# A two-layer graph network on eight cores: reordered stages between the engines, and step tiles of heads 1 to 3 made in pairs

### Which function is being tuned?

```python
def layer0(x, adj, a0, bias):              # only edges of type 1 occur in adj
    e0 = leaky(einsum('bid,bjd->bij', x * a0[:, 0], x))
    alpha = sigmoid(where(adj == 1, e0, -max))
    return einsum('bij,bjd->bid', alpha, x) + bias

def layer1(X, A, W, a_src, a_dst):         # 4 heads of 64 features
    Wh = (X @ W).reshape(B, N, H, F)
    e = leaky_relu(e_src[:, :, None, :] + e_dst[:, None, :, :], 0.2)
    alpha = softmax(where(A > 0, e, -1e9), axis=2)
    return elu(einsum('bijh,bjhf->bihf', alpha, Wh)).reshape(B, N, H * F)

x = layernorm(x + layer0(x, adj, ...))
x = layernorm(x + layer1(x, adj, ...))
```

### What was edited?

In the first opening, three of the four left halves of `edge` tiles that ScalarE made and the right halves of tiles 1 to 3 go to VectorE. In the second opening, VectorE makes the low part of tile 0 in one instruction, where ScalarE made a second copy and GpSimd subtracted; the sums are taken from PSUM earlier (`free_sum`). ELU's Relu and the add of x1 for the first batch, before on ScalarE and GpSimd, become one VectorE instruction for each row tile. The high part of the next x is copied by ScalarE in two halves, not by VectorE in one piece. In the closing, GpSimd's power gives way to a square root on ScalarE and a reciprocal on VectorE; head 2 is finished by ScalarE with the division as its scale; the last store is issued by ScalarE. The step tiles of heads 1 to 3 are made two at a time.

```diff
# order in the first opening, and the pieces of edge
+    FAR_BY_VECTOR = 3
+        def late_edges_of(b):
+            return LATE_EDGES if later(b) else LATE_EDGES[-1:]
...
                         squash(b, 1)
-                        for t in LATE_EDGES:
+                        for t in late_edges_of(b):
                             late_edge(b, t)
-                        far_edge(1)
-                    if later(b):
-                        late_edge(b, RT // 2)
...
                 for t in range(2, RT):
-                    high_alpha(b, t - 1)
                     if b == 0 and t == 2:
                         copy_x_low(0)
                         copy_x_low(1)
+                    high_alpha(b, t - 1)
                     if later(b) and t == 2:
-                        for late in LATE_EDGES[1:]:
+                        for late in LATE_EDGES:
                             late_edge(b, late)
                     squash(b, t)
-                    if b == 0 and t in (2, 3):
-                        for far in range(2, 5) if t == 2 else range(5, RT):
+                    if b == 0 and t in (3, 4):
+                        for far in range(FAR_BY_VECTOR + 1, 6) if t == 3 else range(6, RT):
                             far_edge(far)
...
+            def build_far(t):
+                dve.wait_ge(far_adj_in[group_of(t)], 16)
+                nc.vector.tensor_scalar(edge[:, t, HN:N], adj_cols[:, t, HN:N], 1.0, None, ALU.is_equal).then_inc(far_built, 1)
# second opening: low part of tile 0; sums; Relu of the first batch's heads
+            def low_first(b):
+                dve.wait_ge(alpha_high, b * RT + 1)
+                nc.vector.scalar_tensor_tensor(alpha_parts[:, 0, 1, :], alpha[:, 0, :], 1.0, alpha_parts[:, 0, 0, :], ALU.add, ALU.subtract
+                                               ).then_inc(first_low, 1)
...
+                    if s >= 3 and later(b):
+                        free_sum(s - 3)
+                    if b == 0 and s + 1 <= FAR_BY_VECTOR:
+                        build_far(s + 1)
                     if s + 1 < RT:
                         leak(b, s + 1)
...
-                elif part == 1:
-                    act.drain()
-                    nc.scalar.activation(heads[:, :, 0:F], heads[:, :, 0:F], ACT.Relu).then_inc(relu_ready, 1)
...
-                    nc.gpsimd.tensor_tensor(out_heads[:, cut], heads[:, cut, 0:F], x1_heads[:, cut], ALU.add).then_inc(relu_added, 1)
...
+                elif stage == "relu":
+                    if t == 0:
+                        dve.wait_ge(divided, b + 1)
+                    nc.vector.scalar_tensor_tensor(out_heads[:, cut], heads[:, cut, 0:F], 0.0, x1_heads[:, cut], ALU.max, ALU.add)
# the next x
-                nc.vector.tensor_copy(x_parts[:, 0], x_rows[:])
...
+                elif part >= 2:
+                    cut = slice((part - 2) * RT // 2, (part - 1) * RT // 2)
+                    act.wait_ge(x_rows_in, b * 16 + 16)
+                    act.wait_ge(summed, b * RT)
+                    nc.scalar.activation(x_parts[:, 0, cut], x_rows[:, cut], ACT.Copy).then_inc(next_x_high, 1)
...
+                    if h in (1, 2) and t == 3:
+                        prepare_next(1 + h)
# pairs of step tiles
-                    if k >= RING:
-                        act.wait_ge(step_ready, b * (H * RT) + LIFTED[k - RING] + 1)
-                    nc.scalar.activation(above[:, k % RING, :], src_all[:, h, :], ACT.Relu, bias=dst_steep[:, t, h:h + 1], scale=STEEP
+                    if n >= RING:
+                        act.wait_ge(step_ready, b * (H * RT) + n - RING + 1)
+                    nc.scalar.activation(above[:, n % RING, :], src_all[:, h, :], ACT.Relu, bias=dst_steep[:, t, h:h + 1], scale=STEEP
...
+                def make_pair(n):
+                    own, at, t = slice(n % STEPS, n % STEPS + 2), slice(n % RING, n % RING + 2), n % RT
+                    dve.wait_ge(step_used, b * (H * RT) + n - STEPS + 2)
+                    dve.wait_ge(above_ready, b * NL + LIFTED.index(n + 1) + 1)
+                    nc.vector.tensor_tensor(step[:, own, :], above[:, at, :], edge[:, t:t + 2, :], ALU.min).then_inc(step_ready, 2)
...
                 for n in range(1, H * RT):
-                    make_step(n)
                     h, t = n // RT, n % RT
-                    if n == 4:
-                        prepare_next(5)
+                    if n < RT:
+                        make_step(n)
+                    elif t % 2 == 0:
+                        make_pair(n)
# closing
+                def grow_late():
+                    act.wait_ge(late_inverted, 1)
+                    for t in range(RT):
+                        last = nc.scalar.activation(closing_out[:, t, H - 2, :], attended[:, t, H - 2, 0:F], ACT.Relu,
+                                                    scale=inv_sum[:, t, H - 2:H - 1])
+                    last.then_inc(late_relu, 1)
...
+            def take_roots(half):
+                cut = slice(half * RT // 2, (half + 1) * RT // 2)
+                act.wait_ge(closing_var, half + 1)
+                nc.scalar.activation(root1[:, cut], moments1[:, cut, 1], ACT.Sqrt, bias=eps[:, 0:1]).then_inc(closing_root, 1)
...
-                    nc.gpsimd.tensor_tensor(rstd1[:, cut], var1[:, cut], minus_half[:, cut], ALU.pow).then_inc(closing_rstd, 1)
...
-                        nc.vector.bn_stats(closing_stats[:, t, 1, :], x_rows[:, t, D // 2:D])
+                        nc.vector.bn_stats(closing_stats[:, t, 1, :], x_rows[:, t, (H - 1) * F:D])
...
+                nc.vector.reciprocal(rstd1[:, cut], root1[:, cut])
...
+                act.dma_start(out[B - 1].rearrange("(t p) d -> p t d", p=P)[:, 3 * RT // 4:RT, :], x_rows[:, 3 * RT // 4:RT, :]
+                              ).then_inc(stored, 16)
```

More of the change, by code:

```diff
@@ L75, in fast_path @@
     CHECK_AT = [RT, RT + 1, RT + 1 + H, RT + 1 + 2 * H]
-    CHECK_AT += [CHECK_AT[-1] + n for n in range(1, 7)]
+    CHECK_AT += [CHECK_AT[-1] + n for n in range(1, 8)]
     CHECKS = CHECK_AT[-1]
@@ L357, in later, with late_until, early_until, low_made @@
             return b >= 1
+        def late_edges_of(b):
+            return LATE_EDGES if later(b) else LATE_EDGES[-1:]
+        def late_until(b):
+            return sum(len(late_edges_of(done)) for done in range(b))
+        def early_until(b):
+            return b * RT - late_until(b)
+        def low_made(b, t):
+            return b * (RT - 1) + min(b, 1) + t + (0 if later(b) else 1)
         def nothing(*_):
@@ L433, in store_closing @@
             def store_closing():
-                for t0 in range(0, RT, CLOSING_STEP):
+                for t0, by_vector, by_act in ((0, 1, 1), (RT // 4, 1, 3), (RT // 2, 3, 3)):
                     cut = slice(t0, t0 + CLOSING_STEP)
[L436 to L440, removed]
+                    sp.wait_ge(closing_low_ready, by_vector)
+                    sp.wait_ge(closing_high_ready, by_act)
                     sp.dma_start(out[B - 1].rearrange("(t p) d -> p t d", p=P)[:, cut, :], x_rows[:, cut, :]).then_inc(stored, 16)
@@ L472, in prepare @@
                         split_bias()
-                elif part == 3:
+                elif part == 3 and b == 0:
                     split_alpha(b, 0)
@@ L630, in squash @@
                 act.wait_ge(scored, b * RT + t + 1)
-                if t >= 2:
-                    act.wait_ge(alpha_ready, b * RT + t - 1)
+                if t == 2 and later(b):
+                    act.wait_ge(first_low, b)
+                elif t >= 2:
+                    act.wait_ge(alpha_ready, low_made(b, t - 2))
                 elif later(b):
@@ L650, in high_alpha @@
                 own, high = alpha[:, t % 2, 0:width], alpha_parts[:, t % 2, 0, 0:width]
-                if later(b):
+                if later(b) and t == 0:
+                    nc.scalar.activation(high, own, ACT.Identity, bias=ones[:, 0:1]).then_inc(alpha_high, 1)
+                elif later(b):
                     nc.scalar.activation(high, own, ACT.Identity, bias=ones[:, 0:1])
@@ L718, in check_adj, with check_pair @@
                     act.drain()
+                def check_pair(t):
+                    act.wait_ge(adj_in[t], b * 16)
+                    act.wait_ge(adj_in[t + 1], b * 16)
+                    nc.scalar.activation(unused, adj_cols[:, t:t + 2, :].rearrange("p t n -> p (t n)"), ACT.Relu, bias=minus_one[:],
+                                         accum_out=seen[:, t:t + 1]).then_inc(adj_checked, 1)
+                    act.drain()
                 for t in range(2, RT):
-                    high_alpha(b, t - 1)
                     if b == 0 and t == 2:
@@ L734, in main @@
                         high_alpha(b, t)
-                    if t == 2:
+                    if t == 3:
                         finish_last(0)
-                    elif t == 3:
-                        finish_last(1)
+                    elif t == 2:
+                        pass
                     elif closing(b):
```

(103 more changed lines are left out.)

129 lines of the change are left out of this document (58 added, 71 removed).

### What did one profiled run look like?

How to read it: one execution, slowest core, us unless ns; L and a number is a source line. 1 busy time by engine, 2 the same in 40 slices (tenths; PEclk the granted TensorE clock), 3 DMA queues, 4 the chain that set the end, 5 groups by cost and what they waited for, 6 DMA issues and landing times.

```text
span 240.4 us, 7307 instructions; the slowest of 8 cores (239.1 to 240.4 us)
## 1 busy us (share of the span) xinstructions
PE 204.1 (85%) x3006; PEld 177.7 (74%) x3006; DVE 197.9 (82%) x457; ACT 184.0 (77%) x280; POOL 62.0 (26%) x90
## 2 busy tenths in 40 slices
PE   8696989998989899979979869997999999799000
PEld 8253779996659799979857649886789999799000
DVE  1896689978699999999977599986599999989870
ACT  2779999795569998958899975977589999791130
POOL 2323356474000000000073785634000022220040
PEclk9997999999999999999999979999999999999855
DMA  6999204103992000003000000010200000000023
GB/s 141 297 305 315 85 1 131 47 4 97 329 292 74 3 3 3 3 3 90 5 0 3 0 0 3 0 61 30 87 5 1 3 3 5 0 4 5 0 77 106
DMA packets 7522, 15.76 MB, mean 66 GB/s; under 512 B 795, under 2 KB 3132, under 8 KB 7228
## 3 DMA queue, kind: packets, MB, share of 16 engines
q1 hardware_dynamic: 7340, 15.24, 20.5%
q10 hardware_dynamic: 144, 0.00, 0.0%
HBM read 13.15 MB, written 2.10 MB: 63 GB/s over the span
## 4 chain that ended last, share of the span: by engine, by line
PE 35%; DVE 18%; ACT 17%; issue 12%; DVEq 7%; ACTq 3%; DMA 3%; POOL 2%; POOLq 1%; SPq 0%
PE ps L1012 13%; PE ps L1123 9%; ACT alpha L815 6%; PE ps L1039 3%; DVE weights L1422 3%; PE ps L1127 3%; DMA x_cols<-in_xT_halves 3%; PE ps L972 2%; DVEq L1521 2%; ACT ps L639 1%; ACT alpha L638 1%; ACT edge L665 1%; PE ps L1026 1%; DVE alpha L1231 1%; ACTq L718 1%
## 5 line engine op out<-in xcount | busy, mean ns | idle before, releaser
L1123 PE MATMUL ps<-step_rhs,weights 128*128 128x130 f16 x1024 | 82.6, 219 | 3.8 <-DVE weights L1422 3.6
L1123 PEld LDWEIGHTS ps<-step_rhs,weights 128*128 128x128 f16 x1024 | 63.6, 97 | 5.0 <-DVE weights L1422 2.4
L815 ACT ACTIVATE alpha<-weights,dst_steep 128x1024 bf16<-128x1024 f32 x58 | 62.7, 1138 | 5.9 <-DVE weights L1422 5.1
L1127 PE MATMUL ps<-edge_rhs,edge 128*128 128x65 f16 x768 | 67.1, 193 | 0.0
L1127 PEld LDWEIGHTS ps<-edge_rhs,edge 128*128 128x128 f16 x768 | 58.9, 97 | 0.0
L1012 PE MATMUL ps<-x_parts,weights 128*128 128x256 f16 x384 | 46.1, 279 | 2.5 <-DVE x_rows L1308 2.5
L1012 PEld LDWEIGHTS ps<-x_parts,weights 128*128 128x128 f16 x384 | 37.9, 100 | 7.6 <-issue 2.8
L510 POOL TENSOR_TENSOR values<-alpha,values 128x896 f16<-128x896 f32 (+7 forms) x15 | 19.0, 1268 | 84.4 <-ACT alpha L653 70.8
L1422 DVE TENSOR_TENSOR weights<-alpha,edge 128x1024 f16<-128x1024 bf16 x58 | 39.6, 708 | 0.6 <-ACT alpha L815 0.6
L716 ACT ACTIVATE step_rhs<-adj_cols,minus_one 128x1024 f16<-128x1024 int32 x15 | 17.1, 1140 | 0.4
L1243 DVE TENSOR_TENSOR weights<-values,edge 128x2048 f16<-128x2048 f16 (+7 forms) x16 | 12.9, 807 | 3.2 <-POOL values L510 2.1
(11 more groups left out here) (190 smaller groups left out, 384.9 us busy)
## 6 DMA issues: line engine op xcount, KB each, us to landing
adj_cols<-in_adjT SPq DMA_DIRECT2D x9, 512.0 KB, 9.7
adj_cols<-in_adjT_halves SPq DMA_DIRECT2D x6, 512.0 KB, 12.3
x_cols<-in_xT_halves SPq DMA_DIRECT2D x4, 512.0 KB, 5.1
x_rows<-in_x_tiles SPq DMA_DIRECT2D x2, 1024.0 KB, 11.3
out<-prod_leak SPq DMA_DIRECT2D x2, 512.0 KB, 3.3
out<-x_rows SPq DMA_DIRECT2D x4, 256.0 KB, 2.6
adj_cols<-in_adjT_halves SPq DMA_DIRECT2D x2, 256.0 KB, 10.7
W_ext<-in_W SPq DMA_DIRECT2D x1, 256.0 KB, 13.4
```

Source lines behind the costliest of these rows:

```text
L815: nc.scalar.activation(above[:, k % RING, :], src_all[:, h, :], ACT.Relu, bias=dst_steep[:, t, h:h + 1], scale=STEEP).then_inc(above_ready, 1)
L1123: last = nc.tensor.matmul(bank[:, at:at + 2 * F1], step[:, n % STEPS, own], step_rhs[:, part, j, h, :], start=(h >= 1 and i % 3 == 0 and j ...
L1127: last = nc.tensor.matmul(bank[:, at + F1:at + 2 * F1], edge[:, j, own], edge_rhs[:, part, j, h, :], start=False, stop=(j == RT - 1 and pa ...
```

### How long did it take before?

| | before |
|---|---|
| time, median of 3 runs | 242.66 us (242.65 to 243.07) |
| the profiled execution's own time | 242.2 us |
| its span on the slowest core (core 3) | 240.4 us (all cores 239.1 to 240.4) |
| TensorE matmul, weight load busy | 204.1 us (85%), 177.7 us (74%) |
| VectorE busy | 197.9 us (82%) |
| ScalarE busy | 184.0 us (77%) |
| GpSimd busy | 62.0 us (26%) |

### What happened to the run time?

Change in run time: +2.2%.

The changed kernel takes 247.94 us (median of 4 runs, 246.98 to 249.23) where the kernel before took 242.66 us: the ratio is 1.0219, 95% interval 1.0195 to 1.0244. It is 2.2% slower, and outside the range that was forecast. The profiled execution took 246.98 us, its span on the slowest core is 245.2 us.

The account below looks back on a forecast made before the run. No single engine was taken to bound the kernel; each stage is bounded by handovers. Gains of 1.0 + 2.5 + 1.5 = 5.0 us off 242.7 gave 237.7 us, range 234.0 to 241.3.

Parts of the forecast that it names:

- I count 0 there: Heads, paired step tiles: about 0.8 us a batch saved on VectorE, set against waiting for two lifts and ScalarE's copy; net 0.
- First opening, 1.0 us: First score stage: three late and three far edges go from ScalarE to VectorE, which has room; 1.0 us gained.
- Second opening, 2.5 us: Second score stage: ScalarE loses a copy and the Relu, GpSimd's first pass leaves the path, PSUM frees earlier; 2.5 of 4.2 us.
- Closing, 1.5 us: Closing: square root and reciprocal replace two GpSimd powers, last statistics halve to 64 columns, two short steps go; 1.5 us gained.
- The way to the other side: Heads and second opening: copy, later lifts and VectorE's added work cost time; near 248 us, 244 if half shows; slower 0.11.
- the copy of the next x on ScalarE: First batch's heads: ScalarE sets the pace and its 2048-column copy costs some 2 us, within the slower case.
- VectorE's added work: Second opening, within the slower case: VectorE's extra work eats that stage's forecast gain of 2.5 us.
- the chance of slower: Whole kernel: chance 0.11 of being slower, against 0.84 for faster and 0.05 for within 0.2%.

### Why was the prediction wrong?

The forecast was 237.7 us, from three gains of 1.0, 2.5 and 1.5 us and no cost; measured were 247.94 us. Two costs that the sum set at nothing made the outcome:

- *Missed altogether: the order of GpSimd's program.* The change puts GpSimd's two passes over the next columns (2.13 us each) directly behind its last row scaling, by a hunk that the shortened diff does not show. The prediction named the work that leaves GpSimd and never asked beside what the remaining work now runs. It runs on top of VectorE's last normalisation of x1, which grows from 0.41 to 2.20 us; TensorE waits 1.89 us for it on every core, and on two of the eight its clock then falls. From the first product with W to the heads this cost 1.78 us on six cores and 3.3 to 3.5 us on those two. With this order alone put back the kernel took 244.70 us, 3.24 us less. The SBUF — State Buffer page of the Trainium skill, section "SBUF: two separate sides", says that GpSimd and some VectorE instructions share a pair of ports, and that whichever starts first holds it for its whole instruction. The trace agrees: VectorE's instruction began 0.07 us after GpSimd's and ended within 0.15 us of the end of that 2.13 us pass.
- *The step that failed most plainly: "I count 0 there", for step tiles made in pairs.* The saving was sized about right (0.8 us a batch was forecast; a pair saved about 0.07 us, twelve of them 0.8), and the wait of a pair for two lifts (the tiles that ScalarE makes for it) was named, but the two were set against each other as if both were small. A pair starts only when its second lift is done, with whatever ScalarE does between the two. In the first batch a check of 1.33 us stood there, and VectorE waited 2.54 us before one pair. Pairs alone, put into the kernel before, took 245.82 us against 242.44 (ratio 1.0163, interval 1.0123 to 1.0203). With GpSimd's order put back and the check moved behind the second lift the wait fell to 1.22 us, and the kernel took 243.24 us, 1.46 us less than with that order put back alone.

The main cause of the slowdown is these two together: with both undone and the rest kept, the kernel took 240.98 us, 0.5% faster than before (ratio 0.9950, interval 0.9930 to 0.9971). So the rest of the change gained about 1.5 us, where 5.0 were forecast.

The three gains:

- *First opening, 1.0 us: nothing that can be told.* The first product with W starts at 56.98 us in the median of the eight cores, before the change at 56.92, and single cores differ by more than 1 us. ScalarE lost 4.0 us of work in 20 to 40 us, but VectorE, which took it over, rose to 18.57 of 20 us busy and became the one that is waited for: ScalarE now stands 4.5 us there for VectorE's scores.
- *Second opening, 2.5 us: about right on four cores, 2.06 us* from the reading of the first batch's last head to the second batch's heads; on the other four it is 1.05 us (with both costs undone 1.93 and 0.93). The difference of 1 us goes with the clock, which no step of the forecast had. Before the change TensorE waited 1.96 us there for a sum of VectorE, on all eight cores, and on cores 0 to 3 the 24 matmuls behind the wait ran in part at the lower level (4.1 to 4.5 us, on cores 4 to 7 2.78). The change takes the sums earlier; this wait is gone, and the mean clock is 1.00 on all eight. On the slowest core all of the gain is won by 146 us; from there VectorE is busy without a gap to 166 us, with fused adds (about 0.34 us each) in its list. The rows of TensorE before the change, of core 3 and of core 4, which run alike up to here:

```profile
140.25 4.45 PE L1012 MATMUL ps<-x_parts,weights 128*128 128x256 f16 x24 [1.96 <-DVE x_rows L1308]
...
140.31 2.78 PE L1012 MATMUL ps<-x_parts,weights 128*128 128x256 f16 x24 [1.96 <-DVE x_rows L1308]
```

- *Closing, 1.5 us: mis-sized, nothing.* With both costs undone, the stretch behind the reading of the last head is about 1.0 us shorter (15.73 against 16.70 us, medians of the cores), but the second batch's heads still take 1.15 us longer than before the change (51.32 against 50.17), all of it between the readings of the third and the last head. ScalarE finishes head 2 in sixteen small instructions (2.03 and 2.01 us), and in the changed kernel VectorE waits 0.34 and 1.29 us for them ahead of reading the last head, with both costs undone 0.29 and 1.28 us. That this wait makes the 1.15 us is read from the traces; it was not tried by a run.

The way to the other side that was named, pairs that hold the heads up, came true for the pairs in kind, and its time, near 248 us, was close, but by luck. It counted 6 us for the pairs, which cost about 4 (4.26 us less without them), and 2 us for the copy of the next x on ScalarE, which costs the heads nothing (41.29 us to the reading of the third head with copy and single steps, 41.64 before). It also let VectorE's added work eat the second opening's gain, but that gain came; and the GpSimd order was not in it. With 0.11 the chance of slower was far too small.

VectorE's waits in the second batch's closing, kernel after, timelines of VectorE and ScalarE:

```profile
224.17 0.69 DVE L1682 TENSOR_TENSOR x_rows<-x_rows 128x512 f32<-128x512 f32 x1 [0.34 <-ACT x_rows L808]
226.15 0.69 DVE L1685 SCALAR_TENSOR_TENSOR x_rows<-x_cols,x_rows 128x512 f32<-128x512 f32 x1 [1.29 <-ACT x_cols L812]
...
222.11 2.03 ACT L808 ACTIVATE x_rows<-prod_full,inv_sum 128x64 f32<-128x64 f32 x8 [1.48 <-DVE inv_sum L1623]
224.04 2.01 ACT L812 ACTIVATE x_cols<-prod_full,inv_sum 128x64 f32<-128x64 f32 x8
```

What stays open: the check is 1.32 us of the 2.95 us that pairs cost the first batch's heads in the changed kernel. The other 1.6 us and about 0.6 us in the second batch were read from the traces and not taken away one by one.

### What carries over to other kernels?

When work is moved off one engine, read what its remaining work now runs beside: an engine that had slack may start a long pass exactly where another's last short instruction is waited for. Two instructions merged into one save a fixed cost on the engine that runs them, but inherit the later of two inputs and everything that the producer does between them; ahead of a read that the next stage waits for, that was the larger number here (a wait of 2.54 us against 0.07 us saved for each pair). A gain on the busiest engine can be worth no more than the slack of the engine that takes the work, as the first opening showed.

### What did the runs show of the hardware that was not expected?

One GpSimd pass of 2.13 us made a VectorE instruction on 256 columns take 2.20 us instead of 0.38 on all eight cores. In the kernel before, such a pass had stretched a VectorE instruction on 16 columns from 0.17 to 2.03 us, and TensorE waited only 0.53 us behind it. After the wait behind the 2.20 us the clock also fell, but only on two cores. TensorE had been held up for 1.89 us on every core; the windows of 60 to 70 us of core 0 and of core 2 in the same execution (start:end, length, busy us and instructions of TensorE, its weight load, VectorE, ScalarE and GpSimd, then granted clock, DMA share, GB/s):

```profile
60.00:70.00 10.00, 8.49 (x67) 5.81 (x68) 7.25 (x25) 5.41 (x19) 2.53 (x2) 1.00 0.97 320
...
60.00:70.00 10.00, 7.92 (x51) 5.61 (x51) 5.91 (x16) 3.83 (x16) 3.10 (x2) 0.83 1.02 320
```

On core 0 the granted clock stayed at 1.00 (2.4 GHz), and from the stalled normalisation to the heads it took 11.64 us; on core 2 the matmuls behind the wait ran at the lower level (1.2 GHz) for a while, the mean was 0.83, and it took 13.29 us, 1.65 us more. With GpSimd's order put back the same stretch took 9.84 us. In another run that kept the order, with single steps, four of the eight cores had the lower clock there (15.5 us from the first product with W to the heads, the other four 13.9), and before the change the matmuls behind a wait of 1.96 us in the second opening were slowed on four of eight. So one program on eight cores, after the same wait, can differ by more than 1 us from core to core.

Back to back, the pairs saved less than their length suggests (1.23 us for a pair, 0.68 for a single tile). The VectorE: DVE Perf Modes page of the Trainium skill, in its section on the trn2 errata, says that a large tile pays the fixed cost once and many small ones pay it each time. The trace agrees in kind: single tiles followed each other at 0.60 us, pairs at about 1.13 us, so a pair saved about 0.07 us, 24 of them 1.7 us, against the 3.4 us (by the medians) that pairs alone cost.
